# Moving two rotations ahead of a values copy, and two row pieces behind a result copy, on VectorE

### What is the reference?

```python
# full attention of layer 2, 16 heads of 128
scores = jnp.einsum('bqhd,bkhd->bhqk', q, k)
attn = jax.nn.softmax(scores, axis=-1)
ctx = jnp.einsum('bhqk,bkhd->bqhd', attn, v).reshape(b, sq, H * HD)
return ctx @ Wo
...
# mixture of layer 2
topk_logits, topk_idx = jax.lax.top_k(logits, K)
gates = jax.nn.softmax(topk_logits, axis=-1)
lora_update = jnp.sum(delta_topk * gates[:, :, None], axis=1)
...
# memory readout of layer 3, added to x
readout = jnp.einsum('bsm,bmd->bsd', attn, memory_tokens)
...
# grouped attention of layer 3: norm, then rotation of queries and keys
q = rmsnorm(q, q_norm_w).transpose(0, 2, 1, 3)
k = rmsnorm(k, k_norm_w).transpose(0, 2, 1, 3)
q = apply_rope(q, cos, sin)
k = apply_rope(k, cos, sin)
scores = jnp.einsum('bhqd,bhkd->bhqk', q, k) * scale
```

### Which lines change?

`NM` is 32 and `LAST` is 31. In step `LAST - 1` VectorE runs `rotate_keys(0)` and `rotate_queries(0)` ahead of `copy_values4(LAST)`. `middle(LAST - 1)` (the mixture's weights of row 6) and `late(LAST - 1)` (the memory readout of row 5 added to the residual, and the means of the sum) leave that step and run in step `LAST` behind `copy_out4(LAST - 1)`. The other engines' programs stay as they were.

```diff
                 if m > 0:
                     copy_out4(m - 1)
+                if m == LAST:
+                    middle(LAST - 1)
+                    late(LAST - 1)
                 if m + 1 < NM:
                     maxima4(m + 1)
                 early(m)
@@
                     feed(B - 2 + m // 2)
+                if m == LAST - 1:
+                    rotate_keys(0)
+                    rotate_queries(0)
                 if m + 1 < NM:
                     copy_values4(m + 1)
@@
-                middle(m)
-                if m == LAST - 1:
-                    rotate_keys(0)
-                    rotate_queries(0)
+                if m != LAST - 1:
+                    middle(m)
                 if m == LAST:
                     rotate_queries(1)
                     copy_values(0)
-                late(m)
+                if m != LAST - 1:
+                    late(m)
```

### What did one profiled run look like?

How to read it: one execution, slowest core, us unless ns; L and a number is a source line. 1 busy time by engine, 2 the same in 40 slices (tenths; PEclk the granted TensorE clock), 3 DMA queues, 4 the chain that set the end, 5 groups by cost and what they waited for, 6 DMA issues and landing times.

```text
span 1223.0 us, 20024 instructions
## 1 busy us (share of the span) xinstructions
PE 1056.3 (86%) x6810; PEld 803.3 (66%) x6826; DVE 718.2 (59%) x1700; ACT 503.1 (41%) x1785; POOL 319.2 (26%) x440
## 2 busy tenths in 40 slices
PE   6889898599999678879999999997889999994794
PEld 2655565499999546657887877775556666663563
DVE  5567885620222378887565656555767777775334
ACT  2256556132233146665423332333545555551121
POOL 6243422112231225543000000001122222210662
PEclk9999989599999879999999999998999999997897
DMA  6765532889888208000211111031000000001785
GB/s 193 264 197 156 154 118 83 282 323 334 321 327 327 86 1 276 2 1 30 55 36 35 36 35 36 29 109 37 1 1 10 6 5 5 5 5 52 232 256 177
DMA packets 85217, 141.72 MB, mean 116 GB/s; under 512 B 10089, under 2 KB 58489, under 8 KB 79201
## 3 DMA queue, kind: packets, MB, share of 16 engines
q1 hardware_dynamic: 71193, 116.84, 29.1%
q0 software_dynamic: 4416, 12.06, 2.9%
q10 hardware_dynamic: 9508, 11.55, 2.8%
HBM read 117.51 MB, written 22.72 MB: 115 GB/s over the span
## 4 chain that ended last, share of the span: by engine, by line
PE 64%; DVE 12%; DMA 7%; issue 7%; ACT 4%; POOL 3%; SPq 3%; another core or an unknown queue 1%; ACTq 0%; DVEq 0%; POOLq 0%
PE P L968 7%; PE P L978 7%; PE P L1968 5%; PE P L1928 5%; PE P L2061 4%; PE P L2114 4%; PE P L1919 3%; PE P L2067 2%; PE P L2875 2%; DMA scr_qk<-big 2%; PE P L2089 2%; PE P L2103 2%; PE P L1940 1%; PE P L2892 1%; PE P L442 1%
## 5 line engine op out<-in xcount | busy, mean ns | idle before, releaser
L139 POOL TENSOR_TENSOR lrs<-lve,mhalf 128x1 f32<-128x1 f32 x64 | 36.6, 572 | 328.6 <-DVE lve L130 298.4
L576 DVE TENSOR_REDUCE small<-P 128x2 f32<-128x512 f32 x128 | 84.9, 684 | 43.3 <-PE P L403 42.8
L1009 ACT ACTIVATE big<-P,big 128x128 f32<-128x128 f32 x184 | 52.5, 368 | 123.9 <-PE P L968 115.2
L2255 ACT ACTIVATE big<-P,small 128x128 f32<-128x128 f32 x128 | 45.2, 365 | 128.4 <-DVE small L2438 128.4
L656 ACT ACTIVATE big<-P 128x512 f32<-128x512 f32 x128 | 73.7, 600 | 54.6 <-PE P L423 47.5
L968 PE MATMUL P<-big 128*128 128x128 f32 x736 | 87.6, 278 | 0.0
L968 PEld LDWEIGHTS P<-big 128*128 128x128 f32 x736 | 85.5, 195 | 0.3 <-issue 0.2
L1111 DVE COPY big<-P 128x256 f32<-128x256 f32 x23 | 9.8, 425 | 124.9 <-PE P L978 124.9
L978 PE MATMUL P<-big 128*128 128x256 f32 x368 | 83.1, 379 | 0.0
L271 PE MATMUL P<-CT,big 128*128 128x256 f32 (+1 forms) x224 | 67.8, 432 | 7.3 <-ACT big L248 4.1
L978 PEld LDWEIGHTS P<-big 128*128 128x128 f32 x368 | 68.2, 190 | 8.4
(11 more groups left out here) (387 smaller groups left out, 2525.6 us busy)
## 6 DMA issues: line engine op xcount, KB each, us to landing
big<-b_w SPq DMA_DIRECT2D x23, 1028.0 KB
big<-b_w SPq DMA_DIRECT2D x23, 1024.0 KB
big<-scr_qk SPq DMA_DIRECT2D x96, 96.0 KB
big<-keys_t SPq DMA_DIRECT2D x8, 1024.0 KB, 6.3
big<-i_wgu SPq DMA_DIRECT2D x23, 352.0 KB
keys_t<-XNT ACTq DMA_DIRECT2D x24, 256.0 KB, 2.7
big<-moe_y SPq DMA_DIRECT2D x16, 256.0 KB, 4.3
big<-i_wd SPq DMA_DIRECT2D x23, 176.0 KB
```

The costliest lines, as they stand in the source:

```text
L576: dve.tensor_reduce(negM[:, h, :], P[:, h % 2, :].rearrange("p (c s) -> p c s", c=2), AX.X, ALU.max, negate=True).then_inc(a_max, 1)
L1009: act.activation(hT[j % 2][:, f, :], P[:, 2 * (j % 2) + f // 4, f % 4 * 128:f % 4 * 128 + 128], ACT.Gelu_apprx_tanh, bias=w1x[j % 3][:, 2 ...
```

### How fast was the old version?

| | |
|---|---|
| median of 3 runs | 1222.43 us (1216.6 to 1224.52) |
| profiled execution: time, span | 1225.05 us, 1223.0 us |
| TensorE busy | 1056.3 us, 86% of the span |
| VectorE busy | 718.2 us, 59% |
| ScalarE busy | 503.1 us, 41% |
| GpSimd busy | 319.2 us, 26% |
| mean granted TensorE clock | 0.947 of full speed |
| the chain that ended last | TensorE 64%, VectorE 12%, DMA 7%, issue 7%, ScalarE 4% |

### Did it help?

New time over old: 0.9949, so faster.

| | before | changed |
|---|---|---|
| median of 9 runs | 1221.07 us (1215.77 to 1224.52) | 1214.3 us (1210.61 to 1215.92) |
| ratio, 95% interval | | 0.9949 (0.9935 to 0.9963) |
| span of the profiled execution | 1223.0 us | 1213.5 us |

The account below looks back on a forecast made before the run. The prediction took TensorE to be held up by VectorE at the attention hand-over. Resumption about 5.9 us earlier, with a possible clock gain and later waits unpriced, became 6.0 us off 1222.4, so 1216.4 us; range 1211.5 to 1221.0.

Parts of the forecast that it names:

- The wait: TensorE's 7.31 us idle at the hand-over between the attentions, released by VectorE's copy-out; resumption claimed about 5.9 us earlier.
- the 1 to 2 that the prediction named and did not add: Slow TensorE work behind the hand-over idle: a shorter idle may spare it, possibly 1 to 2 us for the group.
- the pieces that moved back … are done before it asks for them: Weights and residual, 1.1 and 1.2 us, run while TensorE turns probabilities, keys and queries, done before TensorE needs them.
- way to slower: Delayed weights and residual hold up TensorE's row pieces and second queries' rotation, say 8 us against 6, giving 1224.5 us.
- a loss in later waits: Waits on squares and exponentials in the steps after the hand-over may take back part of the gain; no size given.
- its sum of 6.0 us: Expected saving for the whole kernel: 6.0 us off 1222.4, so 1216.4 us, half a per cent.

### Why was the prediction right, and where a step of it failed?

**The wait was the right place, and its size was met.** The prediction was that two rotations put into VectorE's idle time, and two row pieces put behind the copy-out, let TensorE resume 5.9 us earlier. By the trace TensorE resumed 7.74 us after the last division's product in place of 13.69, 5.95 us earlier, and its wait for VectorE's copy-out fell from 7.31 to 1.36 us. That is the main cause of the outcome: 5.95 of the 6.90 us gained between that product and the last copy-out of the grouped attention; the timed gain was 6.2 us (4.5 to 7.9). The waits of TensorE, changed kernel, from 836 to 870 us (what waited <- for what: us in total, times, longest us):

```profile
PE P L1975 <- ACT XNT L2267: 2.8, 1, 2.8
PE P L2087 <- ACT big L2340: 2.2, 1, 2.2
PE P L1949 <- DVE big L2449: 1.4, 1, 1.4
PE P L2061 <- DVE big L2579: 1.1, 1, 1.1
```

The wait for the copy-out (L1949) is no longer the longest. TensorE was held up by the place of the copy-out in VectorE's order: the wait fell from 7.31 to 1.36 us with no engine made faster. The Trainium skill's page Perfetto Trace Analysis, section Optimization Strategies, advises that where the matmul engine is idle waiting for others, one works on the engines that block it; this case's trace agrees, with 5.95 us gained at TensorE's resumption by work on VectorE's order alone.

**The two parts share the wait as their durations say.** The rotations moved alone cut the wait to 3.63 us, the row pieces moved alone to 5.05; the resumption came 3.69 and 2.26 us earlier, together the 5.95 of both. Neither alone gave the measured outcome: the rotations alone ran at 0.9982 of the time before (0.9960 to 1.0004), the pieces alone at 1.0004 (0.9987 to 1.0021), the whole change at 0.9949 (0.9935 to 0.9963) and, in a second timing, at 0.9946 (0.9929 to 0.9963).

**The clock gave 1.86 us, within the 1 to 2 that the prediction named and did not add.** Before, TensorE's granted clock was 0.83 in the 11.11 us behind the long wait; after, 1.00. From the resumption to the next values product the work took 3.17 us in place of 5.03, 1.86 less. In the kernel before with the wait filled by seven 128x512 matmuls that nobody reads, TensorE resumed at the old place, and the grouped attention's first maxima came 1.87 us earlier: so the clock is a separate, smaller cause. Of the two parts neither spared it by itself: with the rotations moved alone the work to the next values product took 4.86 us, with the row pieces moved alone 4.56. The Trainium skill's page TensorE: Matmul & The Clock Gate, section What's actually happening, gives two clock levels, 2.4 GHz when busy and 1.2 GHz when idle; the trace agrees, with the same eight turns in 1.92 us behind the long wait and 1.04 behind the short one.

**The step that failed: "the pieces that moved back … are done before it asks for them".** The pieces are the mixture's weights and the memory's residual, and "it" is TensorE. For TensorE this held up to the first maxima: it was busy for all of the 10.16 us from its resumption to them. But the step left out ScalarE, which the pieces held up, and by it the second queries' rotation. The prediction had named a hold-up of that rotation as its way to slower, and had given it no price in its 6.0 us. The chain that ended last in the changed kernel (start us, us, what) now runs through the moved residual of the memory readout:

```profile
844.77 0.34 DVE X L2571
...
846.05 0.57 POOL lrs L139
...
846.64 0.42 DVE XN L134
...
847.60 0.48 ACT big L2336
848.08 0.49 ACT big L2340
848.57 1.04 ACT big L2312 x8
...
849.63 0.69 DVE big L2577
```

The residual (L2571) is normalised, ScalarE squares the row, and only then copies the turned keys (L2336) and queries (L2340) and squares the next queries (L2312), which VectorE's rotation (L2577) waits for. The keys' copy ended up waiting for the row, as ScalarE's program has the square first. With that square put behind the copies the first maxima came 16.98 us after the last division's product in place of 17.90: 0.92 us had been given back. So of 5.95 + 1.86 = 7.81 us, 6.90 were kept. The prediction named both a gain by the clock and a loss in later waits, and its sum of 6.0 us priced neither; that the timed 6.2 lies so close is partly luck, as the two came to only 0.95 us net between the marks (1.86 against 0.92), and 4.5 to 7.9 us does not tell 6.0 from 6.9.

**The way to slower did not happen.** It asked that the delayed pieces cost more than the wait saved; they cost 0.92 us against 5.95.

**What stays open.** Behind the first maxima the changed kernel and the one before took the same 255.35 us to the last copy-out, and a second profile of the changed kernel 255.91. But the two parts alone, the two kernels with the wait filled and the change with the square put behind took 256.67 to 258.82, each with matmuls at half speed in the first grouped steps. In which executions the clock falls there, and whether one of the parts alone brings it about, was not settled. It also leaves the clock's own share of the timed gain uncertain: the kernel before with seven such matmuls in the wait gained 3.2 us timed (1.8 to 4.5), and 0.17 at the last copy-out of its one profile, which is of one of the two slowest of its eight executions.

### What carries over to other kernels?

When an engine works through a row of tasks in order behind an idle wait, look for tasks in the row whose operands are ready before that wait ends: moving two rotations, 4.90 us, ahead brought TensorE's resumption forward by 3.69 us, since they could start only 1.40 us after the start of the last division's product and overran the end of the idle time by 1.22 us. Then put behind the release what the release does not need, and follow what that postponed work feeds on the third engine: here a square on ScalarE that stood ahead of two urgent copies took back 0.92 us. Judge such a change of half a per cent between marks on either side of it, since stages with the same program differed by 7 to 10 us between two executions.

### What did the runs show that was not expected?

TensorE's clock fell to its lower level, 1.2 GHz, in the grouped attention's first steps, with no wait there longer than 2.81 us. In the kernel with the row pieces alone the waits were 1.31, 1.16 and 2.81 us. Its clock was 1.00 from the first maxima to the end of the second wait, 856.73 us, and 0.51 in the 3.48 us behind it. By the stretches of its profile (window, its us, busy us of each engine, clock, DMA share, GB/s) the clock from the first maxima on was 0.86:

```profile
850.88:875.00 24.12, 18.84 (x74) 11.75 (x73) 12.83 (x32) 10.38 (x49) 4.34 (x8) 0.86 0.00 1
```

In the kernel before, with waits of 1.30, 1.15 and 2.81 us at the same places, and in the changed one, with 2.21, 1.15 and 2.81, the clock stayed at 1.00:

```profile
853.80:870.00 16.20, 10.93 (x50) 6.83 (x49) 9.12 (x23) 8.67 (x42) 1.87 (x5) 1.00 0.00 1
```

```profile
854.02:870.00 15.98, 9.81 (x45) 6.22 (x44) 8.94 (x22) 8.42 (x40) 1.70 (x5) 1.00 0.00 1
```

From the first maxima to the first grouped copy-out the row pieces alone took 871.03 - 850.88 = 20.15 us, the kernel before 870.66 - 853.76 = 16.90 and the changed one 870.91 - 854.02 = 16.89. So the length of the waits does not by itself tell where the clock falls. Two gains that add up at the wait, 3.69 and 2.26 us, therefore came out as 2.55 and -0.64 us at the last copy-out when taken one at a time, and as 6.90 together.
